# Cell state in PSUM, a second scan, additions step by step, and layer 1's last products moved

**Profile.** One profiled execution on the slowest core, in us unless ns is written; L12 is line 12 of the kernel. 1 busy time (PEld: TensorE's weight loads), 2 busy tenths in 40 slices (PEclk: granted clock), 3 DMA queues, 4 the chain that ended last, 5 costly groups with the idle time before them and its releaser, 6 DMA issues.

```text
span 259.4 us, 14083 instructions
## 1 busy us (share of the span) xinstructions
PE 233.6 (90%) x5604; PEld 198.4 (76%) x5604; DVE 209.6 (81%) x1239; ACT 142.6 (55%) x907; POOL 5.3 (2%) x15
## 2 busy tenths in 40 slices
PE   3999999999899999999989999999999999999773
PEld 2887877877787887878878787787778787787762
DVE  5488888887888888888888888888888888888884
ACT  3455555555555555555555555555555555555552
POOL 1600000000000000000000000000000000000000
PEclk9999999999999999999999999999999999999755
DMA  6001010010101001010000101001010100000000
GB/s 205 20 14 36 23 43 14 23 44 16 43 20 30 20 20 30 20 40 13 28 29 12 38 20 40 10 20 40 10 40 20 30 20 20 14 19 15 15 3 20
DMA packets 12259, 7.42 MB, mean 29 GB/s; under 512 B 1478, under 2 KB 11980, under 8 KB 12236
## 3 DMA queue, kind: packets, MB, share of 16 engines
q1 hardware_dynamic: 11936, 6.82, 9.0%
q10 hardware_dynamic: 300, 0.28, 0.3%
HBM read 5.00 MB, written 2.10 MB: 27 GB/s over the span
## 4 chain that ended last, share of the span: by engine, by line
PE 43%; DVE 30%; ACT 13%; issue 8%; DMA 2%; POOL 2%; ACTq 0%; POOLq 0%; DVEq 0%
PE a L282 9%; PE fo L257 8%; ACT late_bank L410 7%; DVE cell L492 6%; DVE h_high L499 6%; DVE pair L511 5%; DVE acts L515 5%; PE a L273 4%; PE ig L257 4%; DVE scan_add L486 4%; PE fo L262 3%; PE ig L228 3%; ACT acts L416 3%; PE fo L228 3%; PE a L233 3%
## 5 line engine op out<-in xcount | busy, mean ns | idle before, releaser
L257 PE MATMUL fo<-h_high,wh_part 128*128 128x32 f16 x762 | 59.3, 179 | 16.7 <-DVE h_high L499 10.4
L257 PEld LDWEIGHTS fo<-h_high,wh_part 128*128 128x128 bf16 x762 | 36.5, 97 | 29.5 <-DVE h_high L499 27.6
L262 PE MATMUL fo<-h_low,wh_part 128*128 128x32 f16 x508 | 52.9, 180 | 0.0
L400 ACT ACTIVATE late_bank<-fo 128x32 f32<-128x32 f32 x128 | 23.3, 182 | 46.8 <-PE fo L262 46.1
L273 PE MATMUL a<-h_high,w1x_part 128*128 128x32 f16 x768 | 45.1, 177 | 1.0 <-DVE h_low L504 0.9
L415 ACT ACTIVATE acts<-a 128x64 f32<-128x64 f32 x128 | 28.4, 222 | 26.1 <-PE a L282 26.1
L499 DVE SCALAR_TENSOR_TENSOR h_high<-out_gate,late_bank 128x32 f16<-128x32 f32 x128 | 24.0, 187 | 23.1 <-ACT late_bank L410 17.8
L406 ACT ACTIVATE out_gate<-fo 128x32 f32<-128x32 f32 x128 | 25.2, 197 | 30.7 <-PE fo L262 30.7
L276 PE MATMUL a<-h_low,w1x_part 128*128 128x32 f16 x512 | 41.9, 177 | 0.0
L282 PE MATMUL a<-acts,w1h_part 128*128 128x32 bf16 x768 | 40.3, 179 | 0.1
L257 PE MATMUL ig<-h_high,wh_part 128*128 128x32 f16 x762 | 38.4, 177 | 0.0
(11 more groups left out here) (79 smaller groups left out, 445.9 us busy)
## 6 DMA issues: line engine op xcount, KB each, us to landing
xT<-in_x_dram SPq DMA_DIRECT2D x16, 128.0 KB, 2.1
x_add<-in_x_dram SPq DMA_DIRECT2D x32, 64.0 KB, 1.8
out_dram<-outT SPq DMA_DIRECT2D x32, 64.0 KB, 1.6
wx_s<-in_L_cond_Wx_dram SPq DMA_DIRECT2D x1, 256.0 KB, 3.1
wh_raw<-in_L_cond_Wh_dram ACTq DMA_DIRECT2D x1, 256.0 KB, 3.6
w_raw<-in_L_cond_weight_dram SPq DMA_DIRECT2D x1, 256.0 KB, 4.1
bias_rows<-in_biases_dram ACTq DMA_DIRECT2D x1, 3.0 KB
condT<-in_cond_dram ACTq DMA_DIRECT2D x1, 16.0 KB, 4.2
```

What stands on the lines that cost most here:

```text
L257: nc.tensor.matmul(gate_step(q, j), wh_part[:, w, q * P:(q + 1) * P], h_high[:, (j - 1) % PARTS, :], start=False, stop=False, skip_group_c ...
L262: mm = nc.tensor.matmul(gate_step(q, j), wh_part[:, w, q * P:(q + 1) * P], h_low[:, (j - 1) % PARTS, :], start=False, stop=w == 1, skip_gr ...
```

**Old kernel.**

| what | value |
|---|---|
| time, median of 3 runs (lowest to highest) | 261.37 us (260.93 to 261.54) |
| time of the profiled execution | 261.22 us |
| span of the profile | 259.4 us |
| busy PE / DVE / ACT, of the span | 90% / 81% / 55% |
| granted TensorE clock, mean | 0.968 |
| chain that ended last: PE / DVE / ACT / issue | 43% / 30% / 13% / 8% |
| ACT L400, forget: reads PSUM, writes PSUM | 182 ns mean |
| ACT L410, tanh of the cell: reads SBUF, writes PSUM | 202 ns mean |
| ACT L406, output gate: reads PSUM, writes SBUF | 197 ns mean |
| DVE L492, scan | 287 ns mean |
| DVE L531 / L539, additions of 128 columns | 266 / 267 ns mean in mid-kernel |

**Reference program.**

```python
# layer 0 (LSTM), for every step t
a = x_t @ Wx + b + prev_h @ Wh
i, f, o = sigmoid(a[:, :H]), sigmoid(a[:, H:2*H]), sigmoid(a[:, 2*H:3*H])
g = tanh(a[:, 3*H:])
next_c = f * prev_c + i * g
next_h = o * tanh(next_c)
x = x + hs                      # x1 = x + layer 0

# layer 1 (UGRNN), on x1
m = concatenate([x1_t, h]) @ weight + bias
c = tanh(m[:, units:])
g = sigmoid(m[:, :units] + 1.0)
h_new = g * h + (1.0 - g) * c
out = x1 + h_new
```

**Patch.** The cell's scan now writes PSUM, where ScalarE's tanh reads it; a second, equal scan writes `cell_kept` in SBUF, which the next step's product with the forget gate reads. The forget gate and tanh share one bank, as before, and the cell has another. The additions of x and of layer 1's result, 128 columns every fourth step before, are done every step with 32 columns, between the dependent operations of layer 1's state. On TensorE, `layer1_low` now comes ahead of the projection or bias piece of the step and not behind it.

```diff
-        cell = sb("cell", [P, N, 2])
+        cell_kept = sb("cell_kept", [P, N, 2])
...
-        late_bank = bank("late_bank")
-        forget, tanh_c = late_bank[:, 0:N], late_bank[:, N:2 * N]
+        cell_bank, act_bank = bank("cell_bank"), bank("act_bank")
+        cell = cell_bank[:, 0:2 * N].rearrange("p (n two) -> p n two", two=2)
+        forget, tanh_c = act_bank[:, 0:N], act_bank[:, N:2 * N]
...
                         low(GATE_O, j, o_summed)
                         layer1_rest(r, l)
+                        layer1_low(r, l)
                     if more:
                         (projection or bias piece k)
...
-                    if not (first and j == 0):
-                        layer1_low(r, l)
...
-                nc.vector.tensor_tensor(scan_add[:, :, 1], forget[:, :], cell[:, :, 1],
+                nc.vector.tensor_tensor(scan_add[:, :, 1], forget[:, :], cell_kept[:, :, 1],
                                         ALU.mult).then_inc(scan_in_ready, 1)
...
+                for to, done in ((cell, cell_ready), (cell_kept, kept_ready)):
+                    nc.vector.tensor_tensor_scan(to[...], scan_mul[...], scan_add[...],
+                                                 0.0, ALU.mult, ALU.add).then_inc(done, 1)
...
+            def add_layer0(j, x_count):
+                i, slot, o = j % RING, j // HS % SLOTS, j % HS * N
+                if j % HS == 0:
+                    dve.wait_ge(x_add_in[slot], x_count)
+                nc.vector.tensor_tensor(x1T[:, i, :], hT[:, i, :], x_add[:, slot, o:o + N],
+                                        ALU.add).then_inc(x1_ready, 1)
...
+            def add_layer1(j, free):
+                i, slot, o = j % RING, j // HS % SLOTS, j % HS * N
+                if j % HS == 0:
+                    dve.wait_ge(out_free[slot], free)
+                nc.vector.scalar_tensor_tensor(out=outT[:, slot, o:o + N], in0=u_of(j), scalar=0.5,
+                                               in1=x1T[:, i, :], op0=ALU.mult, op1=ALU.add).then_inc(out_ready, 1)
...
             def until_cell(s0, j, first):
-                layer1(s - 2, (j - 2) % BODY)
-                keep(s, first and j == 0)
-                layer1_low(s - 2, (j - 2) % BODY)
-                cell_state(s)
-                if k == 0 and not (first and half == 0):
-                    add_layer0(slot, s0 + 16 if half else s0)
-                if k == 2 and not (first and half == 0):
-                    add_layer1(slot, s0 + 16 if half else s0)
+                layer1_pair(s - 2, l1)
+                add_layer0(l0, s0 + 16 if j else s0)
+                layer1_state(s - 2, l1)
+                add_layer1(l2, s0 + 16 if j > 2 else s0)
+                layer1_rest(s - 2, l1)
+                keep(s, first and j == 0)
+                layer1_low(s - 2, l1)
+                cell_state(s)
```

More of the change, by code:

```diff
@@ L109, in two_layer_recurrence @@
         f_ready, tanh_c_ready, cell_ready = sem("f_ready"), sem("tanh_c_ready"), sem("cell_ready")
+        kept_ready = sem("kept_ready")
         scan_in_ready = sem("scan_in_ready")
@@ L189, in store @@
             def store(h, slot):
-                sp.wait_ge(out_ready, h + 1)
+                sp.wait_ge(out_ready, HS * (h + 1))
                 sp.dma_start(out_h[h], outT[:, slot, :]).then_inc(out_free[slot], 16)
@@ L207, in groups @@
                         if not last:
-                            sp.wait_ge(x1_ready, h + 1)
+                            sp.wait_ge(x1_ready, HS * (h + 1))
                             load_add(h + SLOTS, slot)
@@ L442, in _ @@
             nc.vector.memset(scan_add[:, :, :].rearrange("p n two -> p (n two)"), 0.0).then_inc(out_free[1], 16)
-            nc.vector.memset(cell[:, :, :].rearrange("p n two -> p (n two)"), 0.0).then_inc(cell_zero, 1)
+            nc.vector.memset(cell_kept[:, :, :].rearrange("p n two -> p (n two)"), 0.0).then_inc(cell_zero, 1)
             nc.vector.memset(forget[:, :], 0.0).then_inc(out_free[2], 16)
@@ L491, in cell_state @@
                 dve.wait_ge(scan_in_ready, 2 * s + 2)
[L492 to L495, removed]
+                for to, done in ((cell, cell_ready), (cell_kept, kept_ready)):
+                    nc.vector.tensor_tensor_scan(to[:, :, :].rearrange("p n two -> p (n two)"),
+                                                 scan_mul[:, :, :].rearrange("p n two -> p (n two)"),
+                                                 scan_add[:, :, :].rearrange("p n two -> p (n two)"),
+                                                 0.0, ALU.mult, ALU.add).then_inc(done, 1)
             def hidden(s, j):
@@ L506, in hidden, with layer1_pair @@
                                                op1=ALU.subtract).then_inc(low_ready, 1)
-            def layer1(r, j):
+            def layer1_pair(r, j):
                 i = (j - 1) % RING
@@ L513, in layer1, with layer1_state @@
                                                op1=ALU.mult).then_inc(pair1_ready, 1)
+            def layer1_state(r, j):
                 dve.wait_ge(pair1_ready, r + 1)
@@ L517, in layer1, with layer1_rest @@
                                                op1=ALU.add).then_inc(u_ready, 1)
+            def layer1_rest(r, j):
                 dve.wait_ge(u_ready, r + 2)
@@ L525, in layer1_low @@
                                         ALU.subtract).then_inc(u_low_ready, 1)
[L527 to L542, removed]
@@ L544, in until_cell @@
-            def until_cell(s0, j, first):
-                s, half, k = s0 + j, j // HS, j % HS
-                slot = (half - 1) % SLOTS
-                if not (first and j < 2):
-                    layer1(s - 2, (j - 2) % BODY)
+            def add_layer0(j, x_count):
[4 more added lines that the diff above has]
+                                        ALU.add).then_inc(x1_ready, 1)
@@ new lines, in add_layer1 @@
+            def add_layer1(j, free):
[4 more added lines that the diff above has]
+                                               in1=x1T[:, i, :], op0=ALU.mult, op1=ALU.add).then_inc(out_ready, 1)
+            def until_cell(s0, j, first):
+                s = s0 + j
+                l0, l1, l2 = [(j - back) % BODY for back in (1, 2, 3)]
+                layer1_runs = not (first and j < 2)
+                if layer1_runs:
+                    layer1_pair(s - 2, l1)
+                if not (first and j < 1):
+                    add_layer0(l0, s0 + 16 if j else s0)
+                if layer1_runs:
+                    layer1_state(s - 2, l1)
+                if not (first and j < 3):
+                    add_layer1(l2, s0 + 16 if j > 2 else s0)
+                if layer1_runs:
+                    layer1_rest(s - 2, l1)
@@ L570, in _ @@
             hidden(T - 1, BODY - 1)
-            layer1(T - 2, BODY - 2)
-            layer1_low(T - 2, BODY - 2)
-            add_layer0(SLOTS - 1, 16 * (HALVES // SLOTS))
-            layer1(T - 1, BODY - 1)
-            add_layer1(SLOTS - 1, 16 * (HALVES // SLOTS))
+            layer1_pair(T - 2, BODY - 2)
+            add_layer0(BODY - 1, T)
+            layer1_state(T - 2, BODY - 2)
+            add_layer1(BODY - 3, T)
+            layer1_rest(T - 2, BODY - 2)
+            layer1_low(T - 2, BODY - 2)
+            add_layer1(BODY - 2, T)
+            layer1_pair(T - 1, BODY - 1)
+            layer1_state(T - 1, BODY - 1)
+            dve.wait_ge(u_ready, T + 1)
+            add_layer1(BODY - 1, T)
 _INS = ["x", "cond_1024", "L0_cond_Wx", "L0_cond_Wh", "biases", "L1_cond_weight"]
```

**Forecast.** The prediction took one recurrent step's length, 1.91 us, as the bound, with layer 0's chain and VectorE's queue meeting in it. Steps of 1.80 us gave 261.4 - 13.4 = 248 us; it took 247.5 us, range 244.5 to 252 us.

**Effect.** New time over old: 0.951, so faster.

The changed kernel takes 247.85 us (247.76 to 250.14, 4 runs) against 261.15 us for the kernel before in the same runs. The ratio is 0.951 (95% interval 0.945 to 0.957): 13.3 us less, and 0.35 us above the predicted 247.5 us.

The account below looks back on a forecast made before the run.

Parts of the forecast that it names:

- The projection steps: Layer 1's pair starts 0.57 us after `h_high`; moving `layer1_low` gives these steps the early form, 0.43 us and 1.82 us.
- The tightest point: On TensorE, the projection ends just before the next `h_high` arrives; at most some hundredths of a microsecond should show.
- The tanh out of PSUM: ScalarE's tanh reading the cell from PSUM saves some 20 ns per step, from activations of 202 and 182 ns.
- The sum: Steps of about 1.80 us save 0.11 us over some 120 steps, the last eight 0.2 us: 261.4 - 13.4 = 248 us.
- small delays by the added VectorE work: The spread additions and second scan on VectorE together cost about 0.01 us per step.
- a window of 18 steps: Profile stretch of 34.4 us over 18 intervals, read as a mean recurrent step of 1.91 us.
- The last half microsecond: Forecast lowered from 248 to 247.5 us, called equally likely given the spread of the mean step with the window.
- The second scan and the additions: On VectorE, 32-column additions fit gaps of about 0.1 us; the second scan fits off the path, in 0.27 us idle.
- The prediction's way to a slower kernel: Both scans hold `h_high` back 0.15 us in 128 steps, 19 us against 13 gained: 267 us; chance of slower 0.04.

**Why the prediction was right, and which of its terms were off.**

The main cause of the measured 13.3 us is the one call on TensorE that was moved: layer 1's last products now come ahead of the projection. With that move alone the kernel took 250.4 us against 261.8 us, and with the whole change except that move it took 261.1 us. In the traces the 127 steps fell from 244.4 us to 233.0 us by the move alone, and to 230.8 us by the whole change. So 11.4 us of 13.6 us come with the move alone. The other parts gained 2.2 us on top of it, and nothing that can be told from zero without it.

The projection steps. The prediction said that the late products of `u_low` (the lowest bits of layer 1's state) make the pair late, VectorE's first operation on layer 1's gates: 0.57 us after `h_high` (the upper bits of layer 0's hidden state) in place of 0.43 us. The move was to give all steps the form of the early ones. That held: the pair is at 0.43 us, and with or without a projection the steps take 1.81 us, but for about one in 16 that is longer, mostly by 0.07 to 0.08 us. The prediction did not say how far the cause reaches. In the kernel before, layer 1's own recurrence ran through the projection and closed on itself after 1.95 us, while the way from one `h_high` to the next took 1.82 us where the pair was not late. VectorE works in program order and serves both layers, so the slower loop set the step: layer 0's forget gate was written by 152.00 us, but its product stood behind layer 1's operations and started at 152.17 us. The run that shows this cut the projection matmuls to half their columns, which leaves out half of the products with x, and kept the products of `u_low` behind the projection: the kernel took 250.7 us and the steps 1.82 us. Of the 0.22 us that this took out of layer 1's loop only 0.13 us came back, since the other loop then bound. If TensorE's total work had been the limit, that run would have come to about 237 us, an estimate from 0.26 us less in each of 96 steps. The Trainium skill, "PSUM — Partial Sum Buffer", section "Engine vs sequencer instructions", says that VectorE's queue is strictly first in, first out and that matmuls start and complete in program order. The trace agrees: `u_low`'s products start at 150.99, 0.52 us after the projection ahead of them, though `u_low` was written by 150.53.

What bounds the step now. It is not layer 0's work alone. In the changed kernel VectorE waited 0.02 us per step for the forget gate (2.2 us in 128 steps), so its own queue of both layers' operations is nearly as long as layer 0's way to the gate. An estimate from that: a faster way to the gate alone would give no more than these 0.02 us per step.

The tightest point. The prediction expected at most some hundredths of a microsecond from the projection running up against the next `h_high` products. Nothing of it shows: those products start 0.25 us after `h_high` starts, before and after.

The tanh out of PSUM. This is the term of the prediction that was off. It counted 20 ns for the tanh and nothing for the scan that writes PSUM. The tanh did go from 202 to 182 ns, but the scan into PSUM is longer on the same path: 299 ns, against 291 ns (medians) in the changed kernel with the cell put back into SBUF and one scan. From scan to `h_high` it takes 0.55 us in place of 0.56 us, so the gain is about 0.01 us per step and not 0.02 us. The Trainium skill, "ScalarE: Activation LUTs", section "Step-by-step: what each stage is for", says that ScalarE writes PSUM faster than SBUF, as ScalarE lies closer to PSUM and VectorE closer to SBUF. The trace agrees on ScalarE: 182 ns into PSUM against 197 ns into SBUF for its two sigmoids out of PSUM (forget and output gate). The 299 ns against 291 ns of VectorE's scan fit it too, but the kernel with 291 ns also lacks the second scan. For the source, the Trainium skill, "VectorE: DVE Perf Modes", section "The TRN2 errata", gives ScalarE, for results written to SBUF, 224 cycles out of SBUF and 172 out of PSUM at 1.2 GHz besides the elements, an estimate of 43 ns for the difference. Here, with the result written to PSUM, it was 20 ns, and the measurement decides.

The sum. The prediction also allowed 0.01 us per step for small delays by the added VectorE work, and none shows: from `h_high` to the scan it takes 1.26 us with the spread additions and without, and `h_high` starts 0.03 to 0.04 us after the tanh ends, as before. Its own terms, 1.82 us less 0.02 us and plus 0.01 us, give 1.81 us, which is what was measured, with both terms 0.01 us too large and cancelling. But it went on with 1.80 us. With 1.81 us its sum would have been about 249.2 us, not 248 us. That the sum came close to 247.85 us is in part luck: 1.80 us is 0.017 us below the mean step after (1.817 us), and the 1.91 us that it read from a window of 18 steps is 0.014 us below the mean step before (1.924 us). The two errors, 2.2 and 1.8 us over 127 steps, nearly cancel. The last half microsecond, from 248 to 247.5 us, rests on no number, and the distance of 0.35 us from the result says nothing for it.

The second scan and the additions. Both were said to fit into idle time, and they do. The second scan starts at 142.82 us, 0.21 us after the first, and does not hold back the tanh or `h_high`. The prediction did not ask whether the additions could have stayed where they were: with the old additions behind both scans, every second step was about 0.03 us longer than its neighbours and 127 steps took 0.9 us more. The times of the versions without the PSUM cell (250.0 us) and without the spread additions (250.8 us) have intervals that overlap that of the full change, so these small shares rest on the steps in single traces.

The prediction's way to a slower kernel, in which the two scans hold `h_high` back by 0.15 us in every step, had no part in the result: the way from the first scan to `h_high` became 0.01 us shorter.

**What to carry to other kernels.**

When two recurrences share engines that work in order, follow each around until it meets itself, with everything that stands in the queue between. Here the longer loop, 1.95 us against 1.82 us, set the step, and cutting 0.22 us out of it gave only the 0.13 us down to the other. Filler work belongs behind the last link that the next engine waits for, not ahead of it, provided that it ends before the first link of the next step arrives, as the projection does here. And count both ends of an operand that moves to another memory: here its reader became 20 ns shorter and its writer some 8 ns longer.

**What was not expected of the hardware.**

The same scan of 64 elements took 299 ns (median) into PSUM, 291 ns into SBUF when it came alone in an otherwise equal kernel, and 265 ns into SBUF when it stood directly behind its twin. The second of the pair started 0.21 us after the first, before the first had ended. The scan into SBUF also differed between kernels that did not change its memory: 286 ns in the kernel before and 291 ns with the move alone. Why is open.

Most loop passes of 16 steps have one or two steps that are longer than their neighbours, by 0.07 to 0.08 us in the changed kernel (1.88 to 1.89 us, for instance at 108.66 us) and by 0.06 and 0.10 us in the kernel before. In the one after 108.66 us the scan starts 0.21 us after `u_low`'s instruction (110.01 against 109.80), where its neighbours have 0.12 us; what held it was not found out. The time ahead of the first `h_high` also varied between 9.7 and 11.2 us from one kernel's profiled execution to another, which is as much as the smaller effects here.
